# Node sums of a graph layer: another order of the closing work, and the last sums made transposed

### What is the reference?

```python
def _L0_gnn_ref(hidden_atom_emb, edge_emb, W1, b1, W2, b2, linear_coef, edge_list):
    hidden_edge_emb = jnp.tanh(edge_emb @ W1 + b1) @ W2 + b2
    msg = hidden_atom_emb[edge_list[:, 1]] * hidden_edge_emb
    attn = jnp.exp(msg @ linear_coef)
    dest = edge_list[:, 0]
    num = jax.ops.segment_sum(msg * attn, dest, num_segments=n)
    den = jax.ops.segment_sum(jnp.broadcast_to(attn, msg.shape), dest, num_segments=n)
    return jnp.where(den > 0, num / den, num)

x = _layernorm(x + _L0_gnn_ref(x, edge_attr_64, ..., edge_index_t), axis=-1)
```

### Which lines change?

In the last part (sixth), the gathered rows become the weights and the pick matrix the moving operand, so that the sums of a block come out transposed, 65 partitions by 128 nodes, four and three blocks to a bank. ScalarE copies each bank to SBUF, and TensorE transposes seven blocks into one bank, from which VectorE adds to acc. The pieces of the fifth part already went this way. The copies of the first six pieces stand ahead of the first group's squares in ScalarE's program, and those of two pieces more ahead of each later group's. In VectorE's list, the steps of a group now stand 2, 4 and 6 events behind its last piece (2, 3 and 5 before), and within an event 1/den of the next group comes first, then 1/std of the group before, then the mean.

```diff
--- before.py
+++ after.py
@@ -242,7 +242,6 @@
         psT, psH1, psH2, psRel, psX, psRank = bank[:6]
         psSums = [bank[6], bank[7]]
         psTail = [bank[0], bank[1], bank[2], bank[4]]
-        psLate = [bank[6], bank[7], bank[0], bank[1]]
         iota_p, coef_p = bank[3][:, 0:P], bank[3][:, P:P + D]
 
 
@@ -327,6 +326,8 @@
 
         xres_in = sem("xres_in")
         turned_kept = sem("turned_kept")
+        half_made = sem("half_made")
+        half_kept = sem("half_kept")
         turned_back = sem("turned_back")
         sums_ready = sem("sums_ready")
         fixed = sem("fixed")
@@ -470,6 +471,12 @@
 
             kind = [e for e in range(len(FINISH)) if (e in ON_VECTOR) == vector]
             return len([e for e in kind if e < f]) + again * len(kind)
+
+        HALVES = [[(0, 4), (4, 7)] if n == 7 else [(0, n)] for _, _, n in SUBS[LATE:]]
+
+        def halves_before(l):
+
+            return sum(len(h) for h in HALVES[:l])
 
         def result(f):
 
@@ -855,17 +862,29 @@
                         for j in range(n):
                             m = pe.transpose(psSums[(k - 1) % 2][:, j * ACC:(j + 1) * ACC], sumT[(k - 1) % 4][:, j * P:(j + 1) * P], ident[0:ACC, 0:ACC])
                         m.then_inc(turned_back, 1)
-                for k in range(LATE, len(SUBS)):
-                    c, b, n = SUBS[k]
-                    l = k - LATE
-                    if l < 2:
-                        pe.wait_ge(sums_ready, LATE - 1 + l)
-                    elif l >= len(psLate):
-                        pe.wait_ge(sums_ready, k - len(psLate) + 1)
-                    pe.wait_ge(pick_ready, TAIL + k + 1)
-                    for j in range(n):
-                        m = pe.matmul(psLate[l % len(psLate)][:, j * ACC:(j + 1) * ACC], pick1(k)[:, j, :], back1(k)[:, j, 0, 0:ACC], start=True, stop=True)
-                    m.then_inc(sum_made, 1)
+                for l in range(len(HALVES) + 1):
+                    if l < len(HALVES):
+                        k = LATE + l
+                        pe.wait_ge(pick_ready, TAIL + k + 1)
+                        for h, (j0, j1) in enumerate(HALVES[l]):
+                            q = halves_before(l) + h
+                            late(pe, half_kept, q - len(psTail) + 1)
+                            for j in range(j0, j1):
+                                m = pe.matmul(psTail[q % len(psTail)][0:ACC, (j - j0) * P:(j - j0 + 1) * P], back1(k)[:, j, 0, 0:ACC],
+                                              pick1(k)[:, j, :], start=True, stop=True)
+                            if j1 < HALVES[l][-1][1]:
+                                m.then_inc(half_made, 1)
+                            else:
+                                m.then_inc(sum_made, 1)
+                    if l > 0:
+                        k = LATE + l - 1
+                        pe.wait_ge(half_kept, halves_before(l))
+                        pe.wait_ge(sums_ready, k - 1)
+                        for h, (j0, j1) in enumerate(HALVES[l - 1]):
+                            q = halves_before(l - 1) + h
+                            for j in range(j0, j1):
+                                m = pe.transpose(psSums[k % 2][:, j * ACC:(j + 1) * ACC], sumT[q % 4][:, (j - j0) * P:(j - j0 + 1) * P], ident[0:ACC, 0:ACC])
+                        m.then_inc(turned_back, 1)
 
             run_steps(pe, step, put, flush, waiting)
             pe.wait_ge(windows_checked, 1)
@@ -1024,11 +1043,26 @@
                 late(act, turned_back, k - 3)
                 nc.scalar.copy(sumT[k % 4][:, 0:n * P], psTail[k % len(psTail)][0:ACC, 0:n * P]).then_inc(turned_kept, 1)
 
+            def keep_halves(l):
+
+                for h, (j0, j1) in enumerate(HALVES[l]):
+                    q = halves_before(l) + h
+                    if j1 < HALVES[l][-1][1]:
+                        act.wait_ge(half_made, l + 1)
+                    else:
+                        act.wait_ge(sum_made, TAIL + LATE + l + 1)
+                    act.wait_ge(turned_back, LATE + max(l - 1, 0))
+                    nc.scalar.copy(sumT[q % 4][:, 0:(j1 - j0) * P], psTail[q % len(psTail)][0:ACC, 0:(j1 - j0) * P]).then_inc(half_kept, 1)
+
             def finish_all(again):
                 if not again:
                     for k in range(LATE):
                         keep_turned(k)
+                l = 0
                 for f in range(len(FINISH)):
+                    while not again and l < min(len(HALVES), FINISH[f][2] - LATE + 5):
+                        keep_halves(l)
+                        l += 1
                     finish(f, again)
                     if f > 0:
                         send(f - 1, again)
@@ -1295,11 +1329,9 @@
                 events = {6: [(find_limits, 0)], 10: [(judge_limits, 0)]}
                 for a in range(len(SUBS)):
                     events.setdefault(a + 3 if a < LATE - 1 else a + 2, []).append((add_sums, a))
-                for f, (b, n, a) in enumerate(FINISH):
-                    k = a + 2
-                    events.setdefault(k, []).append((finish_first, f))
-                    events.setdefault(min(k + 1, LATE + 17), []).append((finish_second, f))
-                    events.setdefault(min(k + 3, LATE + 18), []).append((finish_third, f))
+                for do, behind in ((finish_first, 2), (finish_third, 6), (finish_second, 4)):
+                    for f, (b, n, a) in enumerate(FINISH):
+                        events.setdefault(a + behind, []).append((do, f))
                 for k in range(max(events) + 1):
                     if k < len(SUBS):
                         dve.wait_ge(back1_in[k % TR], (k // TR + 1) * 16)
@@ -1311,12 +1343,8 @@
 
             def add_sums(a):
                 _, b, n = SUBS[a]
-                if a < LATE:
-                    dve.wait_ge(turned_back, a + 1)
-                    made = psSums[a % 2]
-                else:
-                    dve.wait_ge(sum_made, TAIL + a + 1)
-                    made = psLate[(a - LATE) % len(psLate)]
+                dve.wait_ge(turned_back, a + 1)
+                made = psSums[a % 2]
                 nc.vector.tensor_tensor(acc[:, b:b + n, :], acc[:, b:b + n, :],
                                         made[:, 0:n * ACC].rearrange("p (b f) -> p b f", b=n), ALU.add).then_inc(sums_ready, 1)
```

### Where does the old version spend its time?

The page is one execution under the profiler, slowest core; times in us unless marked ns, Lnnn a source line. Parts: engine busy times, 40 slices in busy tenths (PEclk is TensorE's granted clock), DMA queues, the critical chain, the costliest instruction groups (busy, mean ns, idle before and its releaser), DMA issues.

```text
span 2097.7 us, 52049 instructions
## 1 busy us (share of the span) xinstructions
PE 1745.4 (83%) x15750; PEld 1458.8 (70%) x15750; DVE 1447.3 (69%) x3417; ACT 954.8 (46%) x3763; POOL 1560.7 (74%) x1601
## 2 busy tenths in 40 slices
PE   7767777767889999977799998977988988998894
PEld 5545555545678888755588887856877877887794
DVE  7755555545677876755677777856767877877777
ACT  5644444445343444444444444444443454444435
POOL 5777777777777777777777777777777777777755
PEclk9987888888898998977788998988998998999895
DMA  7633433445455656433445655634577535544452
GB/s 198 181 100 97 112 97 103 111 107 152 138 159 136 171 146 163 122 84 81 126 130 142 165 150 136 161 85 126 147 174 197 155 105 152 140 135 118 118 130 67
DMA packets 318060, 278.83 MB, mean 133 GB/s; under 512 B 134700, under 2 KB 260863, under 8 KB 317899
## 3 DMA queue, kind: packets, MB, share of 16 engines
q1 hardware_dynamic: 251203, 213.17, 39.8%
q0 software_dynamic: 50048, 52.95, 7.9%
q10 hardware_dynamic: 16648, 10.75, 2.0%
HBM read 186.66 MB, written 90.03 MB: 132 GB/s over the span
## 4 chain that ended last, share of the span: by engine, by line
POOL 44%; PE 25%; issue 16%; DMA 5%; DVE 4%; ACT 2%; SPq 1%; POOLq 0%; DVEq 0%; ACTq 0%
POOL scattered_rows L649 44%; PE bank L827 8%; DMA scattered_rows<-rows,slot 4%; PE bank L761 4%; PE bank L778 3%; PE bank L771 2%; PE bank L848 2%; PE bank L752 1%; PE bank L759 1%; PE bank L724 1%; ACT rows L932 1%; PE bank L744 1%; PE bank L726 1%; ACT sq L1001 1%; DVE index_f L1245 1%
## 5 line engine op out<-in xcount | busy, mean ns | idle before, releaser
L649 POOL DMA_INDIRECT scattered_rows<-rows,slot x1564 | 1517.8, 970 | 494.5 <-issue 465.7
L1200 DVE TENSOR_REDUCE slot<-bank 128x4 uint32<-128x396 f32 x391 | 221.1, 565 | 456.7 <-DMA scattered_rows<-rows,slot 409.8
L827 PEld LDWEIGHTS bank<-back_all,index_f 128*128 128x128 f32 x3444 | 441.2, 204 | 31.2 <-issue 21.2
L827 PE MATMUL bank<-back_all,index_f 128*128 128x65 f32 x3444 | 438.2, 284 | 16.4 <-DVE acc L1255 16.4
L932 ACT ACTIVATE rows<-rows 128x64 f32<-128x64 f32 x1564 | 411.6, 337 | 0.1
L941 ACT COPY xg<-bank 128x256 f32<-128x256 f32 x391 | 145.6, 372 | 538.0 <-PE bank L771 509.3
L949 ACT COPY edT<-bank 128x256 f32<-128x256 f32 x391 | 143.5, 367 | 493.3 <-PE bank L752 487.5
L724 PE MATMUL bank<-hot,drop_own 128*128 128x396 bf16 x391 | 145.3, 372 | 252.1 <-DVE slot L1200 251.7
L761 PE MATMUL bank<-W2d,h 128*128 128x128 f32 x1564 | 320.0, 334 | 0.0
L778 PE MATMUL bank<-edT,W1d 128*128 128x256 f32 x782 | 299.0, 468 | 4.3 <-ACT edT L949 4.2
L761 PEld LDWEIGHTS bank<-W2d,h 128*128 128x128 f32 x1564 | 236.5, 217 | 55.4 <-issue 16.1
(11 more groups left out here) (146 smaller groups left out, 2874.2 us busy)
## 6 DMA issues: line engine op xcount, KB each, us to landing
ed<-in_edge_attr SPq DMA_DIRECT2D x390, 128.0 KB
rel_all<-relative_dst SPq DMA_DIRECT2D x194, 256.0 KB
back_all<-scattered_rows SPq DMA_DIRECT2D x98, 330.0 KB
scattered_rows<-rows,slot POOLq DMA_INDIRECT x1564
back_all<-scattered_rows SPq DMA_DIRECT2D x49, 264.0 KB
win<-in_x SPq DMA_DIRECT2D x391, 32.0 KB
back_all<-scattered_rows SPq DMA_DIRECT2D x49, 198.0 KB
scattered_rows<-zero ACTq DMA_DIRECT2D x14, 519.8 KB
```

Of the source, the lines that this page charges most:

```text
L649: nc.gpsimd.indirect_dma_start(out=rows_dram[:, :], out_offset=bass.IndirectOffsetOnAxis(ap=slot[:, v, j:j + 1], axis=0), in_=rows[:, v, j ...
L827: m = pe.matmul(psSums[un.half][:, b * ACC:(b + 1) * ACC], pick0[un.c][:, un.pick, b * CAP[un.c] + k, :], back0[un.c][:, un.v, b, k, 0:ACC ...
L1200: nc.vector.tensor_reduce(slot[:, u, :], psRank[:, 0:J * NBK].rearrange("p (j b) -> p j b", j=J), AX.X, ALU.max).then_inc(slot_ready, 1)
```

### How long did it take before?

| | |
|---|---|
| time, median of three runs | 2098.71 us (2097.88 to 2101.64) |
| the profiled execution | 2099.48 us |
| its span | 2097.7 us |
| PE busy | 1745.4 us, 83% |
| weight loads (PEld) | 1458.8 us, 70% |
| GpSimd (POOL) busy | 1560.7 us, 74% |
| VectorE (DVE) busy | 1447.3 us, 69% |
| ScalarE (ACT) busy | 954.8 us, 46% |

### What was expected?

It took a loop of dependences between engines to bound the last 70 us. Terms +2.9 - 0.5 - 2.2 made about 0 at full clock, +2.1 us, less a little, at half clock: 2100.2 us, range 2095 to 2105.

### What happened to the run time?

Change in run time: +0.24%.

| | before | after |
|---|---|---|
| median time, 15 runs each | 2097.88 us (2094.33 to 2101.64) | 2102.98 us (2100.32 to 2105.86) |
| ratio, 95% interval | | 1.0024 (1.0017 to 1.0030) |
| profiled execution, its span | 2099.48 us, 2097.7 us | 2100.7 us, 2098.9 us |

The changed kernel is 0.24% slower, 5.1 us by the medians. The two profiled spans differ by 1.2 us only, because they meet at different moments: the sixth part's first matmul stands at 2025.14 us in the trace after and at 2028.63 in the trace before. Over the eight profiled executions of this study that moment moved between 2023.3 and 2029.9 us, also between kernels whose edge loops are the same.

A forecast was written before the change was run, and what follows sets the result against it.

The forecast's parts named there:

- the case to which it gave 22%: Whole kernel: the change makes it slower by more than 0.2%, chance 0.22.
- What bounds the tail: Last 70 us: no engine is full; a loop of dependences between engines sets the pace.
- The start: Last part's first sums pass PE, ScalarE and PE again; first squares at 2041.4 us, 2.9 us later.
- The end: Behind the sixth group's squares: the sixth and seventh means overlap squares, some 2.2 us saved.
- The five cycles: First to sixth group: 7.3 us each, 8.6 us where VectorE scales; with the table load about 40.4 us, from 40.9.
- PE's clock: PE in the last part: gaps as before, so half clock, 1.2 GHz, expected; about 2.5 us longer over five cycles.
- letting GpSimd work ahead: Between groups: 1/den of the next group no longer waits for this group's mean; no separate size given.
- The sum itself: Last 70 us: +2.9 - 0.5 - 2.2, about 0 at 2.4 GHz; +2.1 us, less a little, at half clock.

### Why was the prediction right in its direction and 2.8 us short?

The main cause of the 5.1 us is the other way of making the last part's sums, with the gathered rows as weights. Alone, on the kernel before, it gave 1.0026 (1.0016 to 1.0037); the new order of VectorE's list alone gave 0.9982 (0.9973 to 0.9991). The sums cost at three places: 2.3 us at the start, where each piece of seven blocks now passes PE, ScalarE and PE again; 2.2 us at the very end, where ScalarE's closing jump takes 2.67 us with the sums alone and 2.76 us with both, and not 0.50 us; and the five cycles from the first group's squares to the sixth's, but there only together with the new order. The cycles are 40.94 us in the kernel before, 40.94 us with the sums alone, 40.11 us with the order alone and 42.68 us with both. That interaction eats the gain of the order: alone it is worth 0.18%, beside the transposed sums nothing that the times show (1.0026 without it, 1.0024 with it).

The prediction said 2100.2 us, no change beyond 0.2% as the likeliest case, and 2095 to 2105 us. Measured were 2102.98 us, inside the range; the ratio of 1.0024 lies just over 0.2%, and its interval begins below it, so that the case to which it gave 22% is the one that the middle of the measurement is in. Part of the nearness is luck: it started from 2098.71 us and the longer series has 2097.88 us for the kernel before, so that the change itself was forecast at 1.5 us and measured at 5.1 us. Point by point:

- **What bounds the tail** (a loop of dependences, no full engine): right. Both halves of the change moved it by shifting waits, with ScalarE's busy time nearly doubled between 2027 and 2045 us (6.81 to 12.74 us) and no loss from that: with the copies cut to 128 columns the kernel kept its start and its cycles.
- **The start**, forecast 2.9 us later because the sums pass PE, ScalarE and PE again: 2.70 us. Right, and for the reason given: with only four of each seven blocks multiplied the first squares came 1.8 us earlier again (10.80 us). The new order itself has 0.35 us of it. The prediction let the first mean stand two events later; the change moves it by one.
- **The end**, 2.2 us shorter because the sixth and seventh means overlap squares: 1.84 us to the last scaling, with the order alone too.
- **The five cycles**, forecast as 40.4 us at full clock and 2.5 us more at half clock, so 42.9 us: 42.68 us. The size is right, the make-up is not, and that the two agree is luck. The cycle was said to be the squares and 2.2 us more, 7.3 us, or 8.6 us where VectorE scales. With the order alone the middle three are 7.75, 7.28 and 7.75 us, near that reading, as the scaling took 1.12 us there and not 1.72 us. With both changes they are 8.85, 7.98 and 8.52 us, for reasons that stand in the next two points. Putting the mean ahead of 1/std, which by the prediction's reading had to gain, made the kernel slower, 1.0034 (1.0022 to 1.0046), because the picks then stood behind a scaling that waited for GpSimd (2.54 us and not 1.09 us), PE behind the picks, and ScalarE's copies behind PE.
- **PE's clock**, forecast at 1.2 GHz as before: missed. It is granted 0.98, 0.69 and 1.00 of 2.4 GHz in the windows that begin at 2027, 2045 and 2055 us, where the kernel before had 0.80, 0.50 and 0.50; over the five cycles it is 0.78, where it was 0.50. So the 2.5 us that were put down to the half clock throughout came with a clock that was low only in parts. Where it is low (0.50 from 2047.2 to 2050.4 us) a piece takes 3.25 us, and VectorE's add waits 2.56 us for it.
- **Missing: VectorE held up behind GpSimd.** The order was credited with letting GpSimd work ahead; its price was left out. After, the first operation of 1/den on 14 columns takes 1.67 us at two places and 0.17 us at others. The two views below show it. In the kernel before, within the five cycles, only one operation of 1/den was held up (0.63 us and not 0.19 us), and two scalings took 1.72 us and not 1.09 us. With the order alone the first four cycles took 1.8 us less than before and the fifth 1.0 us more (8.86 and not 7.87 us); in that fifth, two operations of 1/den of 7 and 4 columns took 1.60 and 1.59 us. Without that loss the order would have gained 1.8 us in the cycles; it gained 0.8 us.
- **Missing: the closing jump.** No term of the sum was there for it, and it is 2.26 us of the 4.7 us. With 72 instructions more ahead of ScalarE's closing work, which add to the 56 of the change, the jump was 0.50 us again and the kernel stood at 1.0007 (0.9998 to 1.0017). That the number of instructions decides is shown; that it does so by where the code lies for its loading is argued, from the instruction packet that stands between ScalarE's closing branch and its drain only in the kernels with the long jump.
- **The sum itself** was not drawn as its terms say: 2.9, -0.5, 2.5 and -2.2 us are 2.7 us, it wrote 2.1 us "less a little" and forecast 1.5 us over the time before. Measured without the jump: 2.70, 1.74 and -1.99 us (the last with the 0.15 us up to the branch), 2.45 us. So the terms were good to 0.3 us in their sum. Of the 3.2 us by which the measured tail (4.7 us longer) lies above the 1.5 us, 2.26 us are the jump and 1.2 us the step from 2.7 to 1.5 us, less those 0.3 us.

GpSimd's passes in the trace after:

```profile
2041.15 2.08 POOL L676 TENSOR_TENSOR back_all<-back_all,xres 128x896 f32<-128x896 f32 x1
```

and VectorE's operations beside them:

```profile
2040.92 0.63 DVE L1348 TENSOR_TENSOR acc<-acc,bank 128x455 f32<-128x455 f32 x1 [0.73 <-PE bank L886]
2041.59 1.67 DVE L1357 TENSOR_SCALAR fix<-acc 128x14 f32<-128x14 f32 x1
2043.30 0.18 DVE L1359 TENSOR_TENSOR fix<-acc,fix 128x14 f32<-128x14 f32 x1
```

The operation of line 1357 starts at 2041.59 and ends at 2043.26, GpSimd's pass ends at 2043.23. The add, which reads one of its operands from PSUM, takes its normal 0.63 us though the same pass begins beside it. The Trainium skill, "SBUF — State Buffer", section "SBUF: two separate sides", says that the pair of ports which VectorE and GpSimd share is an "exclusive lock": a GpSimd operation, or a VectorE operation in a 2-port mode or (against a GpSimd operation that reads SBUF) with two inputs in SBUF, holds it for the whole instruction, and the other waits. The trace agrees as far as it goes: 1.67 us for 14 columns, ending with the other engine's pass. In which mode the operation of line 1357, which has one input, ran, the trace does not show.

The 2.6 us by which the sums lengthen the cycles of the new order (40.11 to 42.68 us) all lie in the middle three, which are 1.10, 0.70 and 0.77 us longer; the first and the last are the same. In each of the three, VectorE comes late to 1/std. With the order alone it starts as soon as ScalarE's root is done; after, 1.2, 0.9 and 0.9 us later, since the add and 1/den stand ahead of it in VectorE's list. In the first of the three it is PE: the piece takes 3.25 us at the low clock, and the add waits for it:

```profile
2051.23 0.63 DVE L1348 TENSOR_TENSOR acc<-acc,bank 128x455 f32<-128x455 f32 x1 [2.56 <-PE bank L886]
2051.46 0.96 ACT L1055 COPY hiT<-bank 65x512 f32<-65x512 f32 x2 [0.20 <-PE bank L886]
2051.89 0.17 DVE L1357 TENSOR_SCALAR fix<-acc 128x14 f32<-128x14 f32 x1
```

In the second the piece takes 1.74 us, and 1/den is held up behind GpSimd for 1.67 us; in the third there is some of both (the add waits 2.15 us, 1/den takes 0.66 us). In the kernel with 72 instructions more, this third one met the low clock for its whole piece, 3.25 us, and the cycle was 8.85 us and not 8.52 us. But the two causes stand in for one another, so a single price for each remains open: with fewer matmuls the adds waited 5.5 us for the turned sums and not 9.4 us between 2026 and 2090 us, and the cycles fell by 0.33 us only, as 1/den was then held up longer.

### What carries over to other kernels?

Where a loop of waits between engines sets the pace, split a change into its halves and time each: here one half gained 0.18%, the other lost 0.26%, and together they lost 0.24%, more than the two add up to. Before work is given to an engine that runs ahead, look at which small operations of its neighbour will then fall into its long passes. And when two programs differ by a microsecond or two, read the trace to its last instruction: the same jump took 0.50 or 2.76 us here, by the number of instructions ahead of it.

### What did the runs show of the hardware that was not expected?

A taken branch at the end of ScalarE's program took 0.50 us to the next instruction in three kernels and 2.49 to 2.76 us in the five that have 56 instructions more ahead of it; in each of those five an instruction packet starts between the two, 0.9 to 1.2 us behind the branch and 1.5 to 1.8 us ahead of the next instruction, and in the three others none does: there it starts 1.0 to 1.5 us ahead of the branch. The number of packets does not tell the two cases apart: the page of the kernel with 128 instructions more counts 84 on that queue, as do four of the five with the long jump. With 128 more it was 0.50 us again. The Trainium skill, "Runtime: NRT & Kernel Launch", section "Instruction fetch mechanics", says that a taken branch to a page of instructions outside the sequencer's window of two has to wait for a DMA fetch of that page. The packet between branch and drain agrees with it; that the page was missing there is not shown directly.

VectorE's operations of 14 columns took 0.17 to 0.24 us by themselves and up to 1.67 us beside a GpSimd pass over 896 columns in the kernel after, and up to 1.97 us in the one with fewer matmuls; its scaling of 896 columns took 1.09 us alone and 2.54 us beside such passes, while its picks of 896 columns and its adds of 455 columns with an operand in PSUM kept their time (1.03 to 1.09 and 0.61 to 0.64 us).
